# More zero products on TensorE in an eight-core Mamba and mixture-of-experts layer

## The diff under test

Three zero products more stand ahead of the first wait for x, one more ahead of the first sum of squares, two more at each of three places between the residual terms (`WARM[0]` to `WARM[2]`), and eight more between the last residual term and the wait for the second norm's `h` (`WARM[3]`).

```diff
                 def own_front():
                     dve_wait("warm")
-                    zeros(bank[6], 7)
+                    zeros(bank[6], 10)
                     pool_wait("center")
                     pe.wait_ge(x_in[FAR], 16)
...
-                    zeros(bank[6], 1)
+                    zeros(bank[6], 2)
                     act_wait("sq_far")
...
-WARM = [4, 2, 2, 2]
+WARM = [6, 4, 4, 10]
```

## The program it belongs to

```python
mod = (_silu(c) @ wmod).reshape(1, 6, 1, -1)
sa, ca, ga, sb, cb, gb = (mod[:, k] for k in range(6))
# ga, gb: their size is kept at 0.25 or above
h = _layernorm(x) * (1 + ca) + sa
x = x + ga * mamba(h)          # in_proj, conv over 4 tokens, silu, scan, gate, out_proj
h = _layernorm(x) * (1 + cb) + sb
x = x + gb * moe(h)            # router: 16 experts, 4 groups, top 2 groups, top 4
...
def moe(x):
    h = jnp.einsum('td,edf->etf', x, gate_w)
    u = jnp.einsum('td,edf->etf', x, up_w)
    y = jnp.einsum('etf,efd->etd', jax.nn.silu(h) * u, down_w)
    return jnp.einsum('td,te->td', y, combine) + shared(x)
```

## The kernel as it stood

| | before |
|---|---|
| time, median of 3 runs | 85.11 us (84.58 to 85.31) |
| profiled execution | 85.26 us; spans of the cores 79.1 to 81.7 us |
| span of the core read below | 81.7 us (core 0) |
| chain that ended last (page, span 81.4 us) | PE 56%, DVE 18%, issue 11%, DMA 5%, ACT 5% |
| mean granted TensorE clock, cores | 0.945 to 0.957 |
| granted clock of core 0, 43.5 to 46.4 us | 1.00 |
| 46.4 to 47.5, 47.5 to 53, 53 to 54, 54 to 62.4 us | 0.52, 0.50, 0.87, 1.00 |
| four product records of 128x256 f32 at 30.60 us | 1.03 us |

### Profiler output for the unedited kernel

One profiled execution on the slowest core, in us unless ns is written; L12 is line 12 of the kernel. 1 busy time (PEld: TensorE's weight loads), 2 busy tenths in 40 slices (PEclk: granted clock), 3 DMA queues, 4 the chain that ended last, 5 costly groups with the idle time before them and its releaser, 6 DMA issues.

```text
span 81.4 us, 1266 instructions; the slowest of 8 cores (79.1 to 81.7 us)
## 1 busy us (share of the span) xinstructions
PE 67.4 (83%) x334; PEld 52.0 (64%) x334; DVE 52.7 (65%) x122; ACT 32.9 (40%) x61; POOL 26.3 (32%) x40
## 2 busy tenths in 40 slices
PE   3979999999999639795893299999999969899900
PEld 1244868898677227682580299999998846556600
DVE  0002298846239999999998889479973796833320
ACT  0603596661899994990023373222352200000000
POOL 4200000006923233999999999100000000000000
PEclk9999999999999999999999855599999999999997
DMA  0799979999600000000000000000000000000020
GB/s 0 137 253 197 211 208 272 299 299 326 258 22 4 0 0 0 0 0 4 0 0 0 0 0 0 8 0 0 0 4 0 0 0 0 0 8 0 0 78 15
DMA packets 1820, 5.29 MB, mean 65 GB/s; under 512 B 336, under 2 KB 976, under 8 KB 1424
## 3 DMA queue, kind: packets, MB, share of 16 engines
q1 hardware_dynamic: 1376, 4.89, 22.2%
q10 hardware_dynamic: 432, 0.26, 1.5%
HBM read 5.02 MB, written 0.13 MB: 63 GB/s over the span
## 4 chain that ended last, share of the span: by engine, by line
PE 56%; DVE 18%; issue 11%; DMA 5%; ACT 5%; DVEq 1%; ACTq 0%
PE bank L318 56%; DMA x_sb<-x 5%; DVE work L1060 2%; DVE work L1194 2%; DVE work L928 2%; DVE v_base L986 2%; DVE hz L1069 2%; DVE bound L923 1%; DVE bound L912 1%; ACT v_exp L672 1%; ACT v_one L679 1%; DVE uC L1048 1%; ACT v_exp L677 1%; ACT normed L681 1%; DVE seg L929 1%
## 5 line engine op out<-in xcount | busy, mean ns | idle before, releaser
L318 PE MATMUL bank<-work,w_down 128*128 128x256 f32 x36 | 9.9, 400 | 0.9 <-DVE work L1194 0.9
L761 ACT ACTIVATE work<-bank 128x512 f32<-128x512 f32 x9 | 5.4, 599 | 10.2 <-PE bank L318 10.2
L1194 DVE TENSOR_TENSOR work<-work,bank 128x512 f32<-128x512 f32 x8 | 5.4, 688 | 3.8 <-PE bank L318 3.8
L318 PEld LDWEIGHTS bank<-work,w_down 128*128 128x128 f32 x36 | 6.1, 189 | 2.6 <-issue 1.5
L318 PE MATMUL bank<-warm 128*128 128x512 bf16 x18 | 6.6, 488 | 1.4 <-DVE warm L1004 1.4
L872 POOL TENSOR_TENSOR w_gate_lo<-w_gate,w_gate_hi 128x384 fp32r<-128x384 f32 x6 | 6.8, 1130 | 0.0
L1189 DVE TENSOR_TENSOR work<-work,bank 128x512 f32<-128x512 f32 x9 | 6.2, 684 | 0.9 <-PE bank L318 0.9
L872 POOL TENSOR_TENSOR w_up_lo<-w_up,w_up_hi 128x384 fp32r<-128x384 f32 x6 | 6.2, 1038 | 0.0
L837 POOL TENSOR_SCALAR scale<-mod 128x1 f32<-128x1 f32 x1 | 0.2, 237 | 15.6 <-ACT mod L711 15.6
L318 PE MATMUL bank<-x_sb,center 128*128 128x256 f32 x6 | 2.7, 582 | 2.8 <-ACT w_skip L726 2.2
L318 PE MATMUL bank<-h_hi,w_gate_hi 128*128 128x256 f32 x18 | 4.7, 351 | 0.0
(11 more groups left out here) (194 smaller groups left out, 162.9 us busy)
## 6 DMA issues: line engine op xcount, KB each, us to landing
w_gate<-w_gate_in SPq DMA_DIRECT2D x1, 1152.0 KB, 9.6
w_up<-w_up_in SPq DMA_DIRECT2D x1, 1152.0 KB, 12.6
w_down<-w_down_in SPq DMA_DIRECT2D x1, 1152.0 KB, 15.2
lates<-lates_in SPq DMA_DIRECT2D x1, 272.0 KB, 6.2
setup<-setup_in SPq DMA_DIRECT2D x1, 263.0 KB, 5.1
w_mod<-w_mod_in SPq DMA_DIRECT2D x1, 256.0 KB, 5.9
projs<-projs_in SPq DMA_DIRECT2D x1, 144.0 KB, 5.6
x_sb<-x ACTq DMA_DIRECT2D x1, 128.0 KB, 4.1
```

Source lines behind the costliest of these rows:

```text
L318: return nc.tensor.matmul(out, lhsT, rhs, start=start, stop=stop)
L761: A(sg[:, q % SG_RING], ps_g[q % 2][:], ACT.Silu).then_inc(sg_ready, 1)
L1194: V.tensor_mul(act_o[:, q], act_o[:, q], ps_comb[q % 2][:]).then_inc(weighed_ready, 1)
```

## Timing with the edit

The kernel now needs 3.2% less time.

The kernel with the change takes 82.20 us (median of 4 runs, 81.59 to 82.40) against 85.21 us (median of 4 runs, 84.58 to 87.90); the ratio is 0.968, with a 95% interval of 0.960 to 0.976. The ratios are those on record and can differ from the quotient of two medians by some thousandths.

A forecast was written before the change was run, and what follows sets the result against it. The prediction took TensorE's clock, not its amount of work, as what the change can move: 85.1 us less 1.6 us behind the second norm and 0.6 us at the start gives 82.9 us, range 82.0 to 84.4.

The forecast's parts named there:

- The clock behind the second norm would be held: Before the router's products, ten zeros leave too short a pause for TensorE's clock to fall, saving TensorE about 2.6 us.
- 1.6 us of that would arrive: In VectorE's routing chain, only its 1.26 us wait for TensorE before cT and some 0.4 us of shorter waits can go.
- 0.6 us at the start: Before the first variance, unbroken work raises the clock sooner: about 0.9 us gained, less 0.3 for the second zero.
- The zeros between the residual terms cost nothing: Two more zeros at each place between the residual terms fit into TensorE pauses of 2.19 and 0.89 us.

## Afterwards

### Why the time was right and its reasons were not

The prediction was 82.9 us and 82.20 us was measured, and that it came so near is luck: the sum was 1.6 us for a clock held behind the second norm and 0.6 us for an earlier clock at the start, and neither shows in the measured time.

The main cause of the measured gain is the length of TensorE's program, not what the zero products do. Four zero products written into a branch that is never taken, with no product more executed, took the kernel from 84.45 to 82.14 us (ratio 0.973). The whole change, with 110 more products in that branch so that its program ends at the same place in a block of 256 instructions as before, took 84.34 us (ratio 0.999, 0.994 to 1.004). The device time less the longest span (the longest time from the first to the last instruction of a core) was about 3.5 us for the programs of 1998 and 2254 instructions, each 206 beyond full blocks of 256, and about 1.6 us for those of 2006 to 2034, which are 214 to 242 beyond. The 2 us are a pause behind the kernel: from a core's last instruction to the next semaphore update it is 2.12 to 3.03 us for the first two and 0.23 us for the others, on every core.

Point by point:

- **The clock behind the second norm would be held.** Mostly right. The pause fell from 2.87 to 1.12 us, and on five of eight cores the granted clock stayed at 1.00 from 46 to 54 us (0.57 to 0.82 before). On the other three it was 0.79: it still fell, later, behind the same pause of 1.12 us. The Trainium skill, "TensorE: Matmul & The Clock Gate", What's actually happening, says that the throttled clock is the default and activity releases it. The five cores agree, but the pause alone doesn't decide: with the start's zeros alone the pause was 2.87 us, and two cores kept 1.00.
- **1.6 us of that would arrive.** This step failed, and it was 1.6 of the 2.2 us forecast. It held that VectorE's wait of 1.26 us for TensorE before the transposed weights (cT) could go. After the change that wait is 1.28 us, because TensorE's last up products wait for the bank that VectorE's raw product of two pairs earlier empties, 0.46 us on core 4. TensorE at twice the clock only comes sooner to its waits for VectorE. From the router's first product to the first one of cT the mean of the cores fell by 0.23 us, from 15.62 to 15.39 us. What the clock does there shows core by core, in eight profiled executions of these kernels: the stretch took 15.93 to 16.00 us on every core with a mean granted clock of 0.79 to 0.80 over it, and 15.03 to 15.75 us on every other (0.89 to 1.00). Before, five of eight cores were of the first kind, after the change none. So on a core the low clock goes with 0.2 to 0.9 us more, but none of it shows in the launch: with the whole change and 110 more products never run, the clock was at 0.987 to 1.000, the stretch took 15.40 us on the mean, and the kernel was no faster.
- **0.6 us at the start.** Not shown. It was read from core 0 alone, where x came at 5.83 us. x's products began at 4.29 to 5.83 us before, mean 5.05. After the change they began at 5.01 to 5.57 us, mean 5.43: on six cores they follow the ten zeros at 5.56 or 5.57 us, which hold them up where x comes early. From there to the first variance product it was 2.02 us on the mean before and 1.76 us after, a gain of 0.26 us that the later start takes back: the variance began at 7.06 us before and at 7.19 us after. The router's products began at a mean of 45.71 us before and 45.48 us after, while the kernel before with four more products in the branch never taken, which executes what the kernel before does, had 45.28 us: the spread between executions is larger than the difference.
- **The zeros between the residual terms cost nothing.** Right on all cores: first residual term to second sum of squares took 12.03 to 12.06 us before and after, since VectorE's chain bounds it. With them alone the kernel took 82.25 us, and the device time less the longest span was 1.55 to 1.57 us, as with every other lengthening: that gain too is the program's length.
- **What was left out:** the 3.56 us between the longest span and the profiled time, which the table before showed and the sum took for a constant without a reason. 2.0 us of the gain came from there. The other 1.0 us between the two profiled executions is not shown to be a gain either: runs of the kernel before had longest spans of 80.3 to 81.7 us, and the median was 80.9 us for it and for the change with 110 products never run.

What stays open is what the pause waits for. The traces have five transfers of instructions of 16 KB on one queue in every kernel, taken here for TensorE's (the records name no engine); the last begins close to the span's end, and no record shows one more. The Trainium skill, "Runtime: NRT & Kernel Launch", Instruction fetch mechanics, says that instructions are refilled in 16 KiB blocks of 256 and that a taken branch whose target isn't at hand waits for a fetch. The size of the transfers agrees, and so does TensorE's own branch over the general path, whose record is 3.30 to 4.07 us long in all eight traces where VectorE's is 0.07 us. In the two kernels with the long pause the next semaphore update comes 1.32 to 1.63 us after the last of the five transfers has landed, on every core, and in the others it comes before that landing. So a wait for code behind the kernel's end, which stands in a block already at hand in one case and not in the other, would fit; what the transfer holds isn't recorded. That the place in a block decides, and not the length as such, rests on two lengths with the long pause, 1998 and 2254, and the second is also the only program with one block more: 2262 instructions, at 214 again, would test it and wasn't run. At which lengths between 206 and 214 instructions beyond full blocks the step lies, and where the far end of the good range is, wasn't tried either.

### What to carry to other kernels

Compare the device time less the longest span before explaining a gain by anything in the span: if that remainder moved, look at the programs' lengths. When an edit adds or takes instructions, run a control that changes the length alone, with instructions in a branch that is never taken, and a second that puts the end of the program back to the same place in a block of 256. Look also at the first semaphore update behind the last instruction. And an engine that is busy without a pause is not thereby the bound: follow what each of its buffers waits for, since the wait that a faster engine should end may be the way to the other engine and back.

### What the runs showed that was not expected

- The step of about 2 us in a launch of 85 us by the length of one engine's program, eight instructions apart, and that it is one pause behind the last instruction, 2.12 to 3.03 us or 0.23 us.
- One of VectorE's routing steps, 16 elements wide, takes 0.16 or 1.05 us, whatever the clock, beside GpSimd's last piece of low weights. Timelines of DVE and POOL after, core 3, and the same step on core 4 behind them:

```profile
50.06 0.16 DVE L1111 TENSOR_TENSOR rt<-rt 128x16 f32<-128x16 f32 x1
```

```profile
50.07 1.04 POOL L872 TENSOR_TENSOR w_up_lo<-w_up,w_up_hi 128x384 fp32r<-128x384 f32 x1
```

```profile
49.48 1.05 DVE L1111 TENSOR_TENSOR rt<-rt 128x16 f32<-128x16 f32 x1
```

```profile
49.48 1.02 POOL L872 TENSOR_TENSOR w_up_lo<-w_up,w_up_hi 128x384 fp32r<-128x384 f32 x1
```

On core 4, 16 elements took as long as GpSimd's whole piece. The stretch from the router's first product to the first one of the transposed weights was 15.06 us on core 3 and 15.72 us on core 4, both with the clock at 1.00 throughout. In the eight traces, where the clock's mean over the stretch was 0.89 or more, it took 15.03 to 15.09 us with the short step and 15.69 to 15.75 us with the long one; where the clock was at 0.79 to 0.80 it took 15.93 to 16.00 us with either. The step was short on 31 cores and long on 33, and on all 64 it and GpSimd's piece begin within 0.01 us of each other. Why it falls out one way or the other wasn't tried.
